# Extra matmuls on constants into a free PSUM bank, around a chain of small matmuls

**Profile.** One profiled execution on the slowest core, in us unless ns is written; L12 is line 12 of the kernel. 1 busy time (PEld: TensorE's weight loads), 2 busy tenths in 40 slices (PEclk: granted clock), 3 DMA queues, 4 the chain that ended last, 5 costly groups with the idle time before them and its releaser, 6 DMA issues. The chain is left out here.

```text
span 397.7 us, 6529 instructions; the slowest of 8 cores (389.6 to 397.7 us)
## 1 busy us (share of the span) xinstructions
PE 359.4 (90%) x2458; PEld 232.2 (58%) x2458; DVE 246.8 (62%) x402; ACT 229.1 (58%) x480; POOL 116.4 (29%) x119
## 2 busy tenths in 40 slices
PE   0977899999998968999999989999999879899996
PEld 0666794337996847433454785226997759333332
DVE  0999436886587956689744735886687964511111
ACT  3825745772359906756546534774248935665662
POOL 2799100000001899799900000000000740001000
PEclk9995989999999988699999989999999977699999
DMA  7400056000000000000101106100000000000111
GB/s 191 173 2 0 1 189 145 0 2 2 2 2 1 1 2 0 0 2 1 71 0 46 48 2 144 25 0 2 2 2 0 2 0 2 1 0 2 69 46 48
DMA packets 4606, 12.17 MB, mean 31 GB/s; under 512 B 736, under 2 KB 3424, under 8 KB 4320
## 3 DMA queue, kind: packets, MB, share of 16 engines
q1 hardware_dynamic: 4576, 11.76, 10.0%
HBM read 5.22 MB, written 3.21 MB: 21 GB/s over the span
## 5 line engine op out<-in xcount | busy, mean ns | idle before, releaser
L1286 ACT ACTIVATE big<-ps,up_b 128x448 f32<-128x448 f32 x112 | 62.8, 634 | 42.0 <-PE ps L1103 41.8
L1103 PE MATMUL ps<-u_sb,up_w 64*128 64x448 f32 x224 | 59.7, 611 | 2.6 <-DVE tk L1453 2.6
L1515 POOL MEMSET tk<- 112x8 f32 x14 | 1.6, 112 | 169.3 <-PE ps L1036 169.3
L1118 PE MATMUL ps<-big,kept_w 128*64 128x448 f32 x224 | 47.4, 550 | 0.0
L1330 DVE TENSOR_SCALAR big<-ps,kept_w 128x392 f32<-128x392 f32 (+1 forms) x64 | 37.9, 636 | 11.2 <-PE ps L935 10.4
L1173 ACT ACTIVATE big<-ps,kept_w 128x392 f32<-128x392 f32 (+1 forms) x64 | 34.8, 595 | 15.8 <-PE ps L935 14.2
L1103 PEld LDWEIGHTS ps<-u_sb,up_w 64*128 64x128 f32 x224 | 23.0, 201 | 35.5 <-ACT big L1286 15.0
L474 DVE SCALAR_TENSOR_TENSOR x<-xin,first_w,x 128x880 f32<-128x880 f32 (+6 forms) x21 | 43.1, 2053 | 0.5
L478 DVE TENSOR_REDUCE ln_sum<-sq 112x8 f32<-112x512 f32 x42 | 28.6, 681 | 16.3 <-ACT sq L1261 10.4
L1535 POOL TENSOR_SCALAR ostage<-u_sb,first_w,y_b 128x448 f32<-128x448 f32 x14 | 17.8, 1271 | 55.9 <-DVE u_sb L1463 32.8
L935 PE MATMUL ps<-parts,l_w 32*128 32x392 f32 (+1 forms) x256 | 33.1, 550 | 0.6 <-DMA parts<-parts 0.6
(11 more groups left out here) (147 smaller groups left out, 673.7 us busy)
## 6 DMA issues: line engine op xcount, KB each, us to landing
parts<-parts SPq DMA_DIRECT2D x24, 98.0 KB, 2.2
xin<-in_x_dram SPq DMA_DIRECT2D x1, 1568.0 KB, 9.0
out_dram<-ostage SPq DMA_DIRECT2D x2, 672.0 KB, 3.0
big<-in_prep_dram SPq DMA_DIRECT2D x1, 1089.0 KB, 12.8
xin<-in_x_dram SPq DMA_DIRECT2D x1, 896.0 KB, 7.7
parts<-parts SPq DMA_DIRECT2D x8, 112.0 KB, 2.3
out_dram<-ostage SPq DMA_DIRECT2D x2, 448.0 KB, 2.5
out_dram<-ostage SPq DMA_DIRECT2D x4, 224.0 KB, 1.9
```

The lines of the kernel that those rows point to most:

```text
L1103: pe.matmul(bank(UP_BANKS[job], CH), up_w[rows, u * P:(u + 1) * P], u_sb[rows, c % U_SLOTS, :], start=True, stop=True).then_inc(up_mm, 1)
L1118: mm = pe.matmul(ps[b * C:(b + 1) * C, DOWN_BANKS[c], 0:CH], wt["w_down"][:, u * C:(u + 1) * C], m_hid[:, c % 2, 2 * u + b, :], start=(u = ...
L1286: act.activation(m_hid[:, c % 2, j, :], bank(UP_BANKS[job], CH), ACT.Gelu, bias=up_b[:, j // 2:j // 2 + 1]).then_inc(gelu_out, 1)
```

**Timings so far.**

- time before: 399.63 us (median of 3 runs, 398.93 to 400.7)
- the profiled execution's own time: 399.89 us
- span of the cores 0 to 7 in it: 389.6, 396.6, 391.5, 396.4, 390.0, 394.0, 397.7, 396.5 us
- mean granted TensorE clock of these cores: 0.955, 0.940, 0.961, 0.940, 0.964, 0.944, 0.940, 0.940
- TensorE busy on core 6: 359.4 us, 90% of its span
- core 6, granted clock in 324:328, 328:332, 332:336, 336:340, 340:344, 344:348, 348:352: 0.50, 0.50, 0.79, 1.00, 0.57, 0.58, 1.00
- core 6, the same in pair 0: 144:148, 148:152, 152:156, 156:160, 160:164, 164:168, 168:172: 0.75, 0.50, 0.90, 0.95, 0.50, 0.69, 1.00
- core 4, granted clock in 325:328, 328:331, and each 3 us on to 349: 0.60, then 1.00 throughout
- core 6, pair 1: TensorE idle before kvt's product, before mix's, before line 1084: 0.78, 0.38, 0.38 us

**Computes.**

```python
# x: (32, 56, 56, 64), fp32 throughout
x = depthwise_conv3x3(x) + x                       # L0
x = x + afno(ln(x, n1))                            # rfft2, two small block layers, irfft2
x = ln(x, n2);  h = x.reshape(B, 56 * 56, 64)
q, k, v = heads(h @ wq.T + bq), ...                # 8 heads of 8 channels
k, v = ln(k), ln(v)                                # per head
kv = einsum('bhnd,bhne->bhde', k, v) / N           # the key-value products: a sum over all tokens
x = x + einsum('bhnd,bhde->bhne', q, kv) @ wo.T + bo
x = ln(x, n3)
x = x + gelu(x @ w_up.T + b_up) @ w_down.T + b_down   # 64 -> 512 -> 64
```

**Patch.** A function `keep_busy(n)` issues n matmuls of `k_centre` (128x128) on 256 columns of `w_down`, both constants in SBUF, into bank 7. Nothing reads the result, and nothing waits for it. One is issued behind each of the last six jobs of key-value products (from the loop's step 14 on, when no new job's keys and values are computed any more), one ahead of each of the two small products, one behind the second, and three ahead of the first up projection, which itself writes bank 7: twelve for each pair of images.

```diff
+                    def keep_busy(n):
+
+                        for _ in range(n):
+                            pe.matmul(bank(7, 2 * P), wt["k_centre"][:, :], wt["w_down"][:, 0:2 * P], start=True, stop=True)
+
                     def kv_products(t):
...
                         if t >= KV_LAG:
                             kv_products(t - KV_LAG)
+                        if t >= KV_JOBS:
+                            keep_busy(1)
+
+                    keep_busy(1)
                     pe.wait_ge(kvt_ready, 1)
                     pe.matmul(bank(0, P), kvt[:, :], wo_v[:, :], start=True, stop=True).then_inc(t1_mm, 1)
+                    keep_busy(1)
                     pe.wait_ge(t1_out, 1)
                     pe.matmul(bank(1, P), wq_g[:, :], t1[:, :], start=True, stop=True).then_inc(mix_mm, 1)
+                    keep_busy(1)
...
                         mm.then_inc(x4_mm, 1)
                         if g == 4:
                             u_transposes(0)
+                    keep_busy(3)
 
                     def up(c, jobs):
```

**Forecast.** TensorE waits on VectorE in short steps and its clock falls to 0.50. About 10.5 us gained over both pairs, perhaps 1 more from small products, less 1.3 for added matmuls: 389.5 us, range 387.0 to 395.0.

**After the run.** Change in run time: -2.7%.

The changed kernel takes 387.67 us (median of 4 runs, 387.21 to 387.82) against 399.28 for the kernel before (median of 4 runs, one more than above): 11.6 us less. Ratios and their 95% intervals are estimates over the runs in the fast state (one run of the first experiment, at 442.62 us, and two of the kernel before beside the experiments were in the slow one), not quotients of the medians; here the ratio is 0.9731, with an interval of 0.9678 to 0.9784. In the profiled execution the slowest core is now core 2 with 385.5 us, where it was core 6 with 397.7.

What follows compares the result with a forecast made beforehand.

Steps and rivals of the forecast that it cites:

- The main cause: Products to up projections: added matmuls fill nearly every TensorE gap, so the clock holds on all cores in most executions.
- the first up projections: Second up projection to first down projection: core 6 takes 10.7 us, core 4 8.2; 2.4 us more per pair.
- the 28 products behind the chain: Line 1084 to second up projection: core 6 takes 11.6 us, about 8.8 at full clock; 2.8 us per pair.
- The chain ahead of it: The small products at full clock: perhaps 1 us more gained, beside about 10.5 for both pairs.
- the price of the added matmuls: Matmuls of 0.44 us each, mostly inside TensorE's waits: about 0.65 us on the path per pair, 1.3 in all.
- one filler between the last two product jobs: The added matmul between the last two product jobs lies on the path; a 256-column matmul costs 0.44 us at full clock.
- The risk that did not come: Clock falls all the same; each extra matmul takes 0.87 us, overhanging by some 4 us per pair: 407.8 us; slower 0.05.

Runs made afterwards that it cites:

- the first experiment: The changed kernel without the three matmuls ahead of the first up projection, the nine ahead of them kept: 393.02 us, ratio 0.9856 against the kernel before.

**Why the prediction was right, and which term was off.**

**The main cause.** TensorE's granted clock no longer falls to half where the engine waits on VectorE in short steps: among the last key-value products, in the chain of two small products behind them, and ahead of the second up projection. The extra matmuls (fillers) keep it busy there, as the prediction said they would. The kernel went from 399.28 to 387.67 us, and in the trace all eight cores hold 1.00 from the last key-value products to the down projections, in both pairs of images. On the slowest core of each trace, the way from the first small product of the chain to the first down projection fell from 24.4 to 18.9 us in the first pair and from 24.6 to 18.9 in the second, together 11.2 of the 12.2 us by which the span became shorter.

**It is the clock, stretch by stretch.** With the extra matmuls in the products and the chain alone, the kernel took 393.02 us, and the first up projections fell to half the clock on every core; with those ahead of the up projections alone it took 394.07 us, and the clock fell in the chain, or in the 28 products over all tokens behind it, on every core. The two gains, 6.2 and 5.2 us, add up to 11.4. With all twelve in place but on 8 columns in place of 256, the clock fell there again on every core and the time was 396.16 us. On a core whose clock fell for the same stretches in that kernel as in the kernel before (a mean of 0.72 from the first small product to the first down projection), this way took 24.32 against 24.45 us: it is the work in the gaps, and hardly the instructions' number or place, that counts.

The Trainium skill, "TensorE: Matmul & The Clock Gate", Part 1, says of the gate on TensorE's clock that "the default state is throttled, and activity releases the throttle". This case's traces agree in the main: the clock fell to 0.50 in and behind the stretches where TensorE waited, and stayed at 1.00 where matmuls filled the waits, though not every wait made it fall (before the change, 5 of 16 cases of core and pair kept 1.00 behind the wait ahead of the second up projection).

**The sizes of the gain.** The prediction took 2.8 us for each pair from the 28 products behind the chain, and 2.4 us from the first up projections, by comparing a core at half clock with one that had kept the full clock in part of the stretch. Measured from the first of those products to the first down projection, the slowest core went from 22.3 to 17.2 us: 5.1, against 5.2 forecast. That a core with another state of the clock stood in the same trace made this term nearly exact. The chain ahead of it, from its first small product to the first of the 28, went from 2.05 to 1.74 us in the first pair and from 2.36 to 1.74 in the second, 0.9 us together; the forecast was perhaps 1.

**The term that was mis-sized: the price of the added matmuls.** The prediction put 0.65 us for each pair on the path, 1.3 in all, mainly one filler between the last two product jobs. In the run without the six fillers among these jobs, cores at full clock took 16.7 us in the first pair and 15.7 in the second from the first product job to the chain; with them 16.7 and 15.9. So they cost nothing in the first pair, where VectorE's last values still come 0.56 us after TensorE is free, and 0.2 us in the second. The fillers in the chain and ahead of the up projections end before what TensorE waits for: at full clock the chain takes 1.74 us with and without them. A smaller term was left out: the clock had begun to fall among the products themselves, and on the slowest core their way in the second pair went from 16.2 us at a mean clock of 0.92 to 15.9 at 1.00, 0.3 us less in spite of the fillers; on five of the eight cores before, it had cost some 2 us in the first pair (18.8 us against 16.7). Some 0.7 us of the shorter span lies outside all these stretches and is not explained. The prediction's sum of about 10 us was therefore low, and 387.67 lies 1.8 us below the likeliest time of 389.5, inside the range of 387.0 to 395.0.

**The risk that did not come.** The way to the other side was that the clock would fall all the same, with every filler at double length, and 407.8 us. A milder form of it was real in the variants: with the six among the products left out, the clock fell on six of the eight cores in the first pair, and the kernel took 391.35 us. The chain at half the clock then took 2.72 us with its fillers, against 2.36 without any in the kernel before. Leaving out the three ahead of the up projections cost 5.4 us, the six among the products 3.7, and these six together with the three of the chain 6.4: each of these groups is needed; no single filler was left out alone.

**What to carry to other kernels.**

Where a chain of small steps leaves TensorE waiting and the granted clock falls behind it, price the fall by the work that runs at half clock afterwards (here 5 us for each pair), and compare cores of the same trace that kept the clock. Independent matmuls on constants into a free bank, as long as the waits that they fill, can hold it: here twelve for each pair, of 256 columns, cost some 0.2 us and brought 11.6 in all, while twelve of 8 columns did not hold it; no size between was tried. Fill all waits of the row and look at every core, since one core that falls sets the time.

**What the runs showed of the hardware that was not expected.**

The same wait does not always have the same effect. In the kernel before, core 4 kept 1.00 through the 1.29 us wait ahead of the second up projection in pair 1, and 11 of 16 cases (core and pair) fell there; with the nine fillers in the products and the chain alone, the wait was 1.30 us and all 16 fell, although TensorE had come to it at full clock and fully busy.

Some falls are left. In the opening of pair 0 all eight cores fall, before and after (on core 2 of the kernel after from 30 to 40 us). At the opening of pair 1, TensorE has been idle for 1.9 us; the timelines of the kernel after show the same 29 records of transposes on core 2 and on core 6:

```profile
224.80 4.92 PE L911 MATMUL ps<-first_w,flat 128*112 128x128 f32 x29 [1.90 <-PEq L1570]
```

```profile
223.05 3.35 PE L911 MATMUL ps<-first_w,flat 128*112 128x128 f32 x29 [1.91 <-PEq L1570]
```

Core 2, at 0.50 there, needs 1.6 us more, and is the slowest core of this execution; core 3 falls there too, and the other six do not. The change leaves these places alone. Why some cores fall at the same wait and others do not stays open.
